# Moving the probability transposes ahead of the output product in a fused decoder layer

### Which function is being tuned?

```python
def _L0_xattn_ref(x, latents, mask, g1, b1, g2, b2, Wq, Wkv, Wout):
    xn = layer_norm(x, g1, b1)
    ln_lat = layer_norm(latents, g2, b2)
    q = ln_lat @ Wq
    kv = jnp.concatenate([xn, ln_lat], axis=1) @ Wkv
    k, v = jnp.split(kv, 2, axis=-1)
    ...
    weight = jnp.einsum('bhld,bhnd->bhln', q * scale, k * scale)
    weight = jnp.where(full_mask[:, None, None, :], weight, neg)
    weight = jax.nn.softmax(weight.astype(jnp.float32), axis=-1)
    out = jnp.einsum('bhln,bhnd->bhld', weight, v)
    out = out.transpose(0, 2, 1, 3).reshape(b, l, heads * dim_head)
    return out @ Wout
...
x = _layernorm(x + _L0_xattn_ref(ctx_1024, x, mask, ...), axis=-1)
logits = xf @ Wr + br      # top 2 of 8 experts
```

### What was edited?

On TensorE and ScalarE a step's projections that stood ahead of the probability transposes now stand behind them, and on TensorE the output product too. On VectorE, at step 1, the copy of V1(3) moves ahead of the residual sum and its statistics.

```diff
@@ ScalarE
                     take_values(*pair(b, j - 1))
-                    for part in before.get(j, ()):
-                        part(b)
                     for q in range(QUAD):
                         take_transposed(b, QUAD * j + q)
-                    for part in after.get(j, ()):
+                    for part in (*before.get(j, ()), *after.get(j, ())):
                         part(b)
@@ VectorE
-            steps = {0: [input_stats, v_part(V1, 1, 1), input_normalised], 1: [residual_sum, v_part(V1, 3, 1), x2_of],
+            steps = {0: [input_stats, v_part(V1, 1, 1), input_normalised], 1: [v_part(V1, 3, 1), residual_sum, x2_of],
...
-            last = {0: [v_part(V1, 1, 1)], 1: [residual_sum, v_part(V1, 3, 1), x2_of], 3: [best_two], 4: [list_places]}
+            last = {0: [v_part(V1, 1, 1)], 1: [v_part(V1, 3, 1), residual_sum, x2_of], 3: [best_two], 4: [list_places]}
@@ TensorE
                     if scored:
                         scores(*pair(b, j + 1))
                     values(*pair(b, j - 1))
+                    transposes(b, j, scored)
                     output(*pair(b, j - 2))
-                    for part in before.get(j, ()):
-                        part(b)
-                    transposes(b, j, scored)
-                    for part in after.get(j, ()):
+                    for part in (*before.get(j, ()), *after.get(j, ())):
                         part(b)
```

### Where does the old version spend its time?

One profiled execution on the slowest core, in us unless ns is written; L12 is line 12 of the kernel. 1 busy time (PEld: TensorE's weight loads), 2 busy tenths in 40 slices (PEclk: granted clock), 3 DMA queues, 4 the chain that ended last, 5 costly groups with the idle time before them and its releaser, 6 DMA issues. The chain is left out here.

```text
span 2527.9 us, 62593 instructions
## 1 busy us (share of the span) xinstructions
PE 2288.1 (91%) x18072; PEld 1961.5 (78%) x18072; DVE 1847.4 (73%) x5340; ACT 1714.0 (68%) x4375; POOL 1069.3 (42%) x1098
## 2 busy tenths in 40 slices
PE   6999999995999999999999999999996399999990
PEld 5778778774777877788778877787775399999990
DVE  6888888884776677667766776667764388878866
ACT  5888888883766676667666776666664366766752
POOL 4445454546334443444343433343332244444424
PEclk9999999997999999999999999999998699999995
DMA  7665555551000000000000000000000477776766
GB/s 196 140 141 137 131 129 131 133 117 39 19 18 11 8 17 18 18 1 17 18 18 6 12 17 18 9 9 17 18 9 5 150 240 228 236 243 224 241 206 208
DMA packets 161045, 224.40 MB, mean 89 GB/s; under 512 B 33920, under 2 KB 127744, under 8 KB 160640
## 3 DMA queue, kind: packets, MB, share of 16 engines
q1 hardware_dynamic: 151008, 202.42, 28.9%
q0 software_dynamic: 9664, 20.53, 2.4%
q10 hardware_dynamic: 224, 0.00, 0.0%
HBM read 140.15 MB, written 24.01 MB: 65 GB/s over the span
## 5 line engine op out<-in xcount | busy, mean ns | idle before, releaser
L1350 POOL TENSOR_TENSOR x_ox_lo<-x_ox,x_ox_hi 128x256 fp32r<-128x256 f32 x129 | 127.4, 988 | 506.5 <-ACT x_ox_hi L1461 506.5
L1453 ACT COPY x_pt<-x_work 128x512 f32<-128x512 f32 x512 | 263.0, 602 | 103.7 <-PE x_work L1925 103.6
L501 ACT ACTIVATE prob<-prob,low 128x128 f32<-128x128 f32 (+1 forms) x512 | 229.2, 451 | 52.3 <-DVE low L728 52.1
L1941 PE MATMUL x_av<-x_pt,x_vx 128*64 128x256 f32 x2064 | 254.8, 389 | 1.9 <-ACT x_pt L1453 1.9
L1631 DVE COPY x_whole<-x_proj 128x512 f32<-128x512 f32 x192 | 132.7, 691 | 142.9 <-PE x_proj L1840 141.8
L1447 ACT ACTIVATE wox<-wox,x_low 128x512 f32<-128x512 f32 x256 | 182.2, 713 | 72.0 <-DVE x_low L1651 72.0
L1343 POOL TENSOR_TENSOR x_k_lo<-x_whole,x_k_hi 128x512 fp32r<-128x512 f32 x128 | 164.6, 1286 | 154.1 <-ACT x_k_hi L1494 150.9
L1941 PEld LDWEIGHTS x_av<-x_pt,x_vx 128*64 128x64 f32 x2064 | 139.1, 138 | 105.9 <-issue 51.8
L2310 ACT ACTIVATE h_t<-h_bank,b_s 128x256 f32<-128x256 f32 x312 | 130.8, 470 | 105.2 <-PE h_bank L2502 95.0
L2502 PE MATMUL h_bank<-xg_hi,w_hi 128*128 128x256 f32 x624 | 178.0, 285 | 22.8 <-DVE xg_lo L2375 21.3
L2261 POOL DMA_INDIRECT expert_rows<-y_s,tokens x78 | 101.0, 1294 | 229.7 <-DVE y_s L2410 211.7
(11 more groups left out here) (310 smaller groups left out, 8138.4 us busy)
## 6 DMA issues: line engine op xcount, KB each, us to landing
w_s<-w SPq DMA_DIRECT2D x156, 512.0 KB, 4.8
k_parts<-k_hi SPq DMA_DIRECT2D x128, 128.0 KB, 2.4
q_parts<-q_hi SPq DMA_DIRECT2D x128, 128.0 KB, 2.4
k_parts<-pos_parts SPq DMA_DIRECT2D x128, 64.0 KB, 2.4
k_parts<-k_lo SPq DMA_DIRECT2D x64, 128.0 KB, 2.4
q_parts<-q_lo SPq DMA_DIRECT2D x64, 128.0 KB, 2.4
w_s<-expert_rows SPq DMA_DIRECT2D x16, 512.0 KB, 4.8
b_s<-b SPq DMA_DIRECT2D x39, 128.0 KB, 2.9
```

What stands on the lines that cost most here:

```text
L501: ins = nc.scalar.activation(s, s, ACT.Exp, bias=low[:, u, c:c + 1], scale=-1.0, accum_out=den[:, u, c:c + 1])
L1350: pool.tensor_tensor(ox_lo[:, m % 2, :], ox[:, m % 2, :], ox_hi[:, m % 2, :].bitcast(F32), ALU.subtract).then_inc(ox_ready.sem, 1)
L1453: nc.scalar.copy(pt[:, PT_AT + u % QUAD, :], work[u % QUAD][:, :]).then_inc(pt_taken.sem, 1)
L1941: ins = matmul(av[DH_X * o:DH_X * (o + 1), 0:S], vx[:, n, DH_X * h:DH_X * (h + 1)], pt[:, u:u + 3:2, n * P:(n + 1) * P], start=(n == 0), s ...
```

### How long did it take before?

| | us |
|---|---|
| time, median of 3 (lowest to highest) | 2530.97 (2526.84 to 2531.72) |
| the profiled execution's own time | 2529.67 |
| its span | 2527.9 |
| TensorE matmul busy | 2288.1 (91%) |
| VectorE busy | 1847.4 (73%) |
| ScalarE busy | 1714.0 (68%) |
| from 1000 to 1083 us, one pass of cross-attention: TensorE busy | 81.05 of 83.00, granted clock 1.00 |
| the same stretch: VectorE busy, ScalarE busy | 58.11, 57.58 |
| from 900 to 1740 us: TensorE waits for VectorE ahead of the transposes of the inputs | 18.0 in 11 waits, longest 1.7 |
| the same stretch: TensorE waits for VectorE ahead of the probability transposes | 3.3 in 10 waits, longest 0.6 |

### What did the forecast say?

TensorE was taken as the bound in the cross-attention. Losses of 2.2 and 1.9 us less a gain of 1.3 made about 2.8 us a pass, 45 us over 16 passes: 2576 us; predicted 2574 us, range 2550 to 2592.

### Faster or slower?

New time over old: 1.0347, so slower.

The changed kernel took 2617.17 us (median of 4; 2614.03 to 2623.39), the kernel before beside it 2528.9 us (2523.65 to 2531.72). The ratio is 1.0347, with a 95% interval of 1.0334 to 1.0361: 88 us slower.

The account below looks back on a forecast made before the run.

Parts of the forecast that it names:

- sign: Whole kernel: slower, chance 0.84; faster 0.10, within 0.2% 0.06.
- TensorE is the bound, so a new wait of it goes straight into the time.: Cross-attention: TensorE stands still only 21.3 us in 840 us, so shorter VectorE or ScalarE waits bring nothing.
- At step 0 VectorE starts its masked copies late, and 2.2 us a pass are lost.: Step 0: second transpose pair can't start before 1052.75; output (0.8 us) and projection (1.4 us) come behind it.
- At step 2 the residual chain ends 3 to 4 us behind the start of the scores, and the transposes wait 1 to 2.4 us, taken as 1.9.: Step 2: residual chain, put behind the V1(3) copy, ends later than today's 1.6 us; 1.9 us a pass lost.
- No term for the clock.: The forecast sum held only waits and slack; it gave TensorE's clock no size.
- The copy of V1(3) ahead of the residual sum gains 1.3 us a pass.: Wait ahead of the latents' transposes: from 1.66 us a pass to about 0.4, 1.3 us gained.
- The other steps keep a slack of 0.3 to 0.6 us.: Steps other than 0 and 2: about 0.3 to 0.6 us of slack left, no loss in the sum.

### Why was the prediction right in its sign and wrong in its size?

The main cause of the 88 us: the probability transposes write the banks that hold the scores just computed, and at two steps of each pass VectorE is late in copying these out. With the transposes directly behind the value products TensorE stands still there, where before the output product and a projection filled the time. Putting these two steps back, and leaving the other six changed, took the kernel from 3.47% slower to 0.52% slower. The forecast was 2574 us, 45 us slower, between 2550 and 2592; the measured time of 2617 us lies outside.

- *TensorE is the bound, so a new wait of it goes straight into the time.* Right. Its waits in the cross-attention rose from 28.6 to 85.1 us.
- *At step 0 VectorE starts its masked copies late, and 2.2 us a pass are lost.* The mechanism and the wait were right: that step grew from 10.78 to 12.81 us in a pass where the clock held, by 2.0 us. In the pass before it the clock fell and the step took 14.25 us. With step 0 alone put back, 1.48 of the 3.47 points went.
- *At step 2 the residual chain ends 3 to 4 us behind the start of the scores, and the transposes wait 1 to 2.4 us, taken as 1.9.* This is the step that failed, by its size. The masked copies began 4.9 us behind the scores, the transposes waited 2.82 us, and the step grew by 3.8 us where the clock held (10.86 to 14.66), by 4.6 us where it fell. The mechanism was right, and the term was twice its forecast. The chain was longer than in the rows of before, for two reasons that the timeline shows. The copy of V1(3), the last quarter of the second eight heads' values, no longer fills half of the wait for GpSimd's root, 1.32 us instead of 0.66. And the two halves of the normalisation took 2.54 us together, since they fell beside two GpSimd subtractions of 1.27 and 1.31 us; they had taken 1.67 us beside one. With the residual sum ahead of the copy again, and all else as changed, the subtractions fell later against the normalisation, which took 1.75 us, and the transposes of step 2 did not wait. No run took the GpSimd work away, so the part of the subtractions by themselves is read from the traces and not shown by experiment. The Trainium skill, SBUF — State Buffer, section Terms, calls the port pair that these two engines share "Lock-allocated, exclusive, held for the full instruction"; the trace agrees, in that each half took about as long as the subtraction beside it, 1.27 us.
- *No term for the clock.* The sum had waits alone and put the clock at nothing without a reason; this is the second term that failed. Behind a wait of 2.8 us TensorE was granted 0.60 over 4.1 us, a mixture of its two levels of 1.2 and 2.4 GHz, and the 16 transposes took 3.19 us, where behind the same wait at full clock they took 2.31. This did not follow every such wait: step 2 was lengthened by 0.4 us or more in twelve of the loop's 15 passes and kept its full-clock length in three. The run whose waits were filled with repeated value products shows that the waiting brings it: more work, mean clock back from 0.98 to 1.00, and 2599 us instead of 2617. So the clock is worth about 18 of the 88 us. The 24.9 us by which the same 18072 matmuls were busy longer are more than that, as they hold the 0.4 us a pass that the transposes of step 2 take longer at full clock too. The Trainium skill, TensorE: Matmul & The Clock Gate, section What's actually happening, says that the clock is set by how busy TensorE has been recently, with these two levels; the trace agrees, in that the clock fell behind most of the long waits and was 1.00 over the 840 us read of the kernel with filled waits; it also held at 1.00 behind some waits of 2.8 us.
- *The copy of V1(3) ahead of the residual sum gains 1.3 us a pass.* Right for the step itself (10.26 to 8.91 us in the changed kernel), wrong as a term of its own. With this reorder alone the kernel took 0.9986 of the time before, not the 0.992 that 1.3 us a pass would make: step 1 was 1.85 us shorter and step 2 was 1.88 us longer, since x2 was ready later, and its transposes and the projection behind them waited. In the changed kernel it is worse, because the same late chain now holds the probability transposes too. The order of TensorE and ScalarE alone costs 1.49%, the reorder alone gains 0.14%, both together cost 3.47%.
- *The other steps keep a slack of 0.3 to 0.6 us.* Right for steps 3 to 7, which are as long as before, to 0.2 us in 50. Step 1 had it only because VectorE was ahead there after the late step 0: with step 0 put back in the old order it took 9.6 us instead of 8.9.

At full clock the three steps make 2.0 + 3.8 - 1.35, some 4.5 us a pass instead of the forecast 2.8. Over the loop's 15 passes that is an estimate of 67 us, and the clock's 18 us bring it near the 88 measured.

### What carries over to other kernels?

An operation between a product and the next use of its bank is the time that the emptying engine has. Before it is moved away, look up at each step of the pass, not at an average one, when that engine starts: here five of eight steps had the slack, a sixth only as long as the step ahead of it was late, and two had not, one at the loop's turn and one behind a chain through another engine. A move on a second engine that gains in one place delays all that is queued behind it, so the two parts of such a change are to be measured apart and together. And where TensorE is the bound, a wait of 2 to 3 us costs its length and, in some passes, more by the clock behind it; filling the waits with repeated matmuls gave back 18 of the 88 us here.

### What did the runs show of the hardware that was not expected?

- After one wait of 2.82 us TensorE's granted clock was 0.60 over the next 4.1 us; after two waits of 1.43 and 1.10 us with 1.1 us of transposes between them it was 0.53 over 2.9 us in one pass, and stayed at 1.00 in the next with waits of 1.35 and 1.00.
- The same wait does not bring the same clock. Behind the wait of 2.82 us at step 2 the step had its full-clock length of 14.65 us in three of the loop's 15 passes of the changed kernel, and in ten of 15 with step 0 put back. In the kernel before, the wait of 1.66 us ahead of step 2 left that step at 10.9 us in thirteen passes, but in two it took 12.5 us, and in one of these the granted clock was 0.63 over the 4 us from 818 us on.
- VectorE normalises two halves of 128x256 in 0.73 us when GpSimd is idle (the inputs of step 0), and in 2.54 us beside GpSimd's subtractions of 128x512.
- At its loop's turn VectorE starts its first instruction 2.7 us late on average (up to 3.0) and the third masked copy another 0.8 us late, with no releaser that the profile shows; before and after the change alike.
